# The last eight key tiles weighed in fp32, the worst norm's steps moved behind the last mask addition, and a new table of places

## The chip, the cores and the metric

The kernel runs on the 8 cores of one Trainium2 chip. Each core owns 512 of the 4096 nodes and exchanges nothing with the others. The metric is device microseconds of the slowest core. Each core has TensorE (PE), VectorE (DVE), ScalarE (ACT), GpSimd (POOL) and SyncE (SP), each with a program of its own that runs in order and waits on semaphores.

## The reference

Two graph layers with a residual each, on x of 4096 nodes by 128 features and a weighted adjacency of 4096 by 4096:

```python
h = relu(layernorm(x))
agg = adj @ h                                   # layer 1: message passing and a GRU cell
msg = relu(agg @ W_msg.T + b_msg)
r, z = sigmoid(...), sigmoid(...)               # of msg @ W_ih.T + h @ W_hh.T with biases
n = tanh(i_n + r * h_n)
x = x + (1 - z) * n + z * h
h = relu(layernorm(x))                          # layer 2: attention between the nodes
norm2 = norm(h, axis=1)
cos = beta * (h @ h.T) / (norm2 @ norm2.T + 1e-7)
P = softmax(cos + (1 - adj) * -1e9, axis=1)
x = x + P @ h
```

## The kernel before, in words

**Tiles, blocks and slots.** Nodes come in 32 tiles of 128 and 9 blocks (`BLOCKS = (4, 4, 4, 4, 4, 4, 4, 2, 2)`); a core's own nodes are block 0. Since layer 2 needs the new state of all nodes, every core computes layer 1 for all of them, block after block, and layer 2 for its own 512 rows, with the nodes of a finished block as keys and values. The program is written as a walk over *slots*. In slots 0 to 255 TensorE adds up `agg` (eight slots for each tile of nodes); each later slot is a place in the order alone.

**Aggregation.** The adjacency streams in 64 loads of 1 MB, each of two *pieces*. A piece is either *whole*, that is multiplied in fp32 (L1119), or split: ScalarE rounds it to fp16 (L510), VectorE makes the remainder (`low`, L729), and TensorE takes three fp16 products for one (L1122 to L1124). `WHOLE_LOADS` has a row for each eight loads and names those that are whole beside the first block's.

**A block's GRU.** The gates' products, the sigmoids and the candidate's tanh on ScalarE (L527 to L534), and on VectorE the reset part (L771), the candidate's argument (L778), the kept part (L783), the candidate's part (L789) and the gate (L800). TensorE turns the gate back to rows (L1088), VectorE adds the residual (L812) and takes statistics (L819, L825, L833, L834), ScalarE centres to z (L543) and sums squares (L551). Two inverse square roots, of the variance and of the norm, go together in twelve dependent steps on VectorE (L842 to L860). z turned on TensorE gives the keys, high on ScalarE (L556) and low on VectorE (L884). The values are h on ScalarE (L573), split to fp16 high (L578) and low (L894).

**A tile's attention.** Three fp16 products give its logits (L1212 to L1214; banks alternate, so tile t waits for the addition of tile t-2). VectorE adds the mask (`add_mask`, L916) into one of three buffers `p32` (`PB = 3`); it waits for the mask, the roots of the block, the logits and for tile t-3 to be weighed. ScalarE takes the exponential twice, as fp16 (L584) and as fp32 (L585); VectorE makes the low part (L931) and adds the fp32 probabilities to one sum (L925). TensorE weighs the values with twelve fp16 products (L1227, L1229, L1230). Denominators are products with a column of ones (L1219): the sum of tiles 0 to 27 once, in fp32, and tiles 28 to 31 one by one, as high and low halves. VectorE makes the output (L1036, L1039). One mask product (L903) serves four tiles.

**Worst norm.** The reference adds 1e-7 to the product of two norms. If the largest inverse norm, found in L864 to L880 with a turn on TensorE between, passes a bound, a general path computes layer 2 anew; else that path is skipped.

**What sets the order.** Three tables give each step of a block its distance in slots from the block's last aggregation: `STEP` for blocks 0 to 6, `PRE_STEP` for 7, `LAST_STEP` for 8. A tile's logits have a slot of their own (at least 8 apart up to slot 256 and 4 apart behind it, and not ahead of the block's low keys), and `ADD`, `EXP`, `SUM`, `LOW`, `WEIGH` give the other steps' distances from that. An engine's program is what these places put on it, in slot order, so a step that waits holds up all that stands behind it on its engine. TensorE also has *fillers*, products without use: `EARLY_FILL` ahead of the first message part (L1088), and `LATE_FILL` with pairs of slot behind 256 and count (L1258). SP's queue holds loads and mask loads.

## Time and profile before

| | before |
|---|---|
| median of 3 runs | 336.16 us (335.36 to 379.67) |
| profiled execution | 336.32 us, span 334.8 us (core 0); other cores 331.6 to 334.4 us |
| TensorE products busy | 314.9 us, 94% |
| VectorE busy | 283.7 us, 85% |
| ScalarE busy | 207.3 us, 62% |
| DMA | 76.66 MB, mean 229 GB/s |
| chain that ended last | PE 78%, DVE 7%, issue 5%, DMA 4%, ACT 3% |

A share of busy time is a mean over stages: TensorE's slices are at nine tenths or more from the second to the 36th of 40 and then drop, while DMA has all but ended by the 34th. The end has therefore to be read by itself, in the timeline, with the granted clock of TensorE beside it. The span runs from the first to the last instruction of the slowest core; the execution's own time is a little longer.

### The profile page before, as it was taken

To read this page: it belongs to the slowest core of one execution; us is meant where nothing else is said; L and a number is where in the kernel's file an instruction comes from. 1 tells how busy PE (TensorE), PEld (TensorE's weight loads), DVE (VectorE), ACT (ScalarE), POOL (GpSimd) and SP (SyncE) were. 2 spreads that over 40 slices of the span, in tenths; PEclk is the share of its full clock that TensorE was granted. 3 is DMA by queue.
4 is the path that set the end of the run, shared out by engine and by line. 5 is a ranking of instruction groups with operands and counts; after the bars stand their busy time and mean duration, and the time that the engine had idled before them with its cause. 6 is when DMAs were issued, how large, how long until landed. Compare 5 with 4: busy or idle time off the path is not lost.

```text
span 334.8 us, 6413 instructions; the slowest of 8 cores (331.6 to 334.8 us)
## 1 busy us (share of the span) xinstructions
PE 314.9 (94%) x1735; PEld 181.8 (54%) x1735; DVE 283.7 (85%) x609; ACT 207.3 (62%) x390; POOL 1.2 (0%) x9
## 2 busy tenths in 40 slices
PE   3979999999999999999999999999999999998774
PEld 3745554444444554544445445444454678877763
DVE  3586969786989899889988998899889998888944
ACT  2634543455956884688568865887497747456531
POOL 1000000000000000000000000000000000000000
PEclk9999999999999999999999999999999999999898
DMA  6999888687993789768995899499948980300001
GB/s 157 257 343 342 272 301 253 241 277 256 256 350 144 249 276 333 275 219 266 321 326 197 258 311 347 169 292 311 351 144 291 312 288 4 126 1 3 2 0 37
DMA packets 11413, 76.66 MB, mean 229 GB/s; under 512 B 1520, under 2 KB 1648, under 8 KB 2416
## 3 DMA queue, kind: packets, MB, share of 16 engines
q1 hardware_dynamic: 10944, 76.16, 69.3%
q8 instruction: 16, 0.26, 0.3%
q14 instruction: 21, 0.17, 0.2%
q10 hardware_dynamic: 432, 0.07, 0.1%
HBM read 75.96 MB, written 0.26 MB: 228 GB/s over the span
## 4 chain that ended last, share of the span: by engine, by line
PE 78%; DVE 7%; issue 5%; DMA 4%; ACT 3%; DVEq 1%; SPq 0%; ACTq 0%
PE ps L1119 23%; PE ps L1129 11%; PE ps L1122 9%; PE ps L1124 9%; PE ps L1123 9%; DMA xs<-x_nodes 4%; PE ps L1088 3%; PE ps L1258 2%; PE ps L1212 2%; PE ps L1227 2%; PE ps L1214 2%; PE ps L1213 2%; PE ps L1230 2%; PE ps L1229 2%; PE ps L1148 1%
## 5 line engine op out<-in xcount | busy, mean ns | idle before, releaser
L729 DVE SCALAR_TENSOR_TENSOR split_lo<-adj_ring,split_hi 128x1024 f16<-128x1024 f32 x76 | 91.0, 1217 | 0.6 <-ACT split_hi L510 0.6
L1119 PE MATMUL ps<-adj_ring,h_then_message_parts 128*128 128x512 f32 (+1 forms) x216 | 88.7, 546 | 0.6 <-DVE h_then_message_parts L713 0.6
L510 ACT ACTIVATE split_hi<-adj_ring 128x1024 f16<-128x1024 f32 x76 | 75.2, 1042 | 0.0
L1123 PE MATMUL ps<-split_lo,message_parts_hi 128*128 128x512 f16 (+1 forms) x172 | 60.9, 354 | 0.0
L1124 PE MATMUL ps<-split_hi,message_parts_lo 128*128 128x512 f16 (+1 forms) x172 | 60.9, 354 | 0.0
L1122 PE MATMUL ps<-split_hi,message_parts_hi 128*128 128x512 f16 (+1 forms) x172 | 60.9, 354 | 0.0
L1119 PEld LDWEIGHTS ps<-adj_ring,h_then_message_parts 128*128 128x128 f32 x216 | 39.6, 190 | 31.1 <-issue 28.1
L584 ACT ACTIVATE p_hi<-p,p_bias 128x512 f16<-128x512 f32 x32 | 22.9, 716 | 17.5 <-DVE p L916 17.5
L1123 PEld LDWEIGHTS ps<-split_lo,message_parts_hi 128*128 128x128 f16 x172 | 16.8, 98 | 19.1 <-issue 8.3
L1122 PEld LDWEIGHTS ps<-split_hi,message_parts_hi 128*128 128x128 f16 x172 | 16.8, 98 | 16.6 <-issue 6.0
L916 DVE SCALAR_TENSOR_TENSOR p<-ps,keys_part_of_logits,mask_ring 128x512 f32<-128x512 f32 x32 | 23.9, 746 | 2.1 <-PE ps L1214 1.2
L1124 PEld LDWEIGHTS ps<-split_hi,message_parts_lo 128*128 128x128 f16 x172 | 16.8, 98 | 16.0
L1129 PE MATMUL ps<-msgT,wT 128*128 128x512 f32 (+1 forms) x54 | 23.7, 548 | 1.3 <-ACT zT L530 1.3
L1227 PE MATMUL ps<-xs,p_hi 128*128 128x128 f16 x128 | 23.1, 219 | 0.8 <-DVE p_lo L931 0.8
L1129 PE MATMUL ps<-hT_then_keys,wT 128*128 128x512 f32 (+1 forms) x54 | 23.4, 545 | 0.0
L1230 PE MATMUL ps<-xs,p_lo 128*128 128x128 f16 x128 | 23.1, 219 | 0.0
L1229 PE MATMUL ps<-xs,p_hi 128*128 128x128 f16 x128 | 23.1, 219 | 0.0
L585 ACT ACTIVATE p<-p,p_bias 128x512 f32<-128x512 f32 x32 | 22.6, 707 | 0.0
L931 DVE TENSOR_TENSOR p_lo<-p,p_hi 128x512 f16<-128x512 f32 x32 | 21.9, 684 | 0.3 <-ACT p L585 0.3
L534 ACT ACTIVATE nT<-tT,bias 128x512 f32<-128x512 f32 (+1 forms) x9 | 6.1, 675 | 23.6 <-DVE tT L778 23.6
L925 DVE TENSOR_TENSOR p_sum<-p_sum,p 128x512 f32<-128x512 f32 x28 | 19.1, 684 | 0.0
L543 ACT ACTIVATE z<-x_rest,mean_neg 128x128 f32<-128x128 f32 x28 | 9.1, 391 | 15.8 <-DVE mean_neg L833 15.8
(128 smaller groups left out, 442.5 us busy)
## 6 DMA issues: line engine op xcount, KB each, us to landing
adj_ring<-adj_t SPq DMA_DIRECT2D x62, 1024.0 KB, 9.8
mask_ring<-adj_t SPq DMA_DIRECT2D x8, 1024.0 KB, 7.3
xs<-x_nodes SPq DMA_DIRECT2D x2, 512.0 KB, 10.5
xs<-x_nodes SPq DMA_DIRECT2D x1, 768.0 KB, 15.9
wT<-weights_t SPq DMA_DIRECT2D x1, 384.0 KB, 27.1
xs<-x_nodes SPq DMA_DIRECT2D x1, 256.0 KB, 3.6
out_nodes<-x_rest SPq DMA_DIRECT2D x1, 256.0 KB, 2.5
message_weights_by_rows<-weights_t ACTq DMA_DIRECT2D x1, 64.0 KB, 3.8
```

What stands on the lines that cost most here:

```text
L510: nc.scalar.activation(split_hi[:, split_buffer(n), :], piece(n), ACT.Copy, scale=A_SCALE).then_inc(s_hi, 1)
L584: nc.scalar.activation(p_hi[:, t % PB, :], p32[:, t % PB, :], ACT.Exp, bias=p_bias[:, :], scale=NEG)
L729: nc.vector.scalar_tensor_tensor(out=split_lo[:, split_buffer(n), :], in0=piece(n), scalar=A_SCALE, in1=split_hi[:, split_buffer(n), :], o ...
L916: nc.vector.scalar_tensor_tensor(out=p32[:, t % PB, :], in0=LOG[t % 2], scalar=part[:, t:t + 1], in1=masks(g)[:, t % Q, :], op0=ALU.mult, ...
L1119: last = nc.tensor.matmul(sums, lhsT=u0[:, j, :], rhs=piece(n)[:, part], start=j == 0, stop=j == NT - 1)
L1122: nc.tensor.matmul(sums, lhsT=u0_hi[:, j, :], rhs=hi, start=j == 0, stop=False)
L1123: nc.tensor.matmul(sums, lhsT=u0_hi[:, j, :], rhs=lo, start=False, stop=False)
L1124: last = nc.tensor.matmul(sums, lhsT=u0_lo[:, j, :], rhs=hi, start=False, stop=j == NT - 1)
L1129: return nc.tensor.matmul(dst, lhsT=wT[:, w, :], rhs=rhs, start=start, stop=stop, skip_group_check=True)
L1227: nc.tensor.matmul(sums, lhsT=block_cols(hi, r), rhs=vals_hi[:, t, :], start=t == 0 and r == 0, stop=False, skip_group_check=True)
L1229: nc.tensor.matmul(sums, lhsT=block_cols(hi, r), rhs=vals_lo[:, t, :], start=False, stop=False, skip_group_check=True)
L1230: last = nc.tensor.matmul(sums, lhsT=block_cols(lo, r), rhs=vals_hi[:, t, :], start=False, stop=final, skip_group_check=True)
```

## The change

- Tiles 24 to 31 (blocks 6, 7 and 8, `WHOLE_FROM`) are weighed in fp32: four products with the fp32 probabilities and with unsplit values, instead of twelve. For these tiles the fp16 exponential, the low part and the split of the values go.
- The probabilities of tiles 0 to 24 (`SUMMED = 25`) are summed on VectorE; from tile 25 on denominators are taken on TensorE, in fp32, four products of one column a tile. Tile 24 is still summed.
- The worst norm's steps of block 8 stand behind the last mask addition, its turn ahead of the last weighing, and the choice of path behind the output.
- The three tables of places, the offsets and the fillers are new; tile 30's slot goes from 295 to 291 and tile 31's with it. One load more in all is whole, and others are whole than before.

```diff
--- before.py
+++ after.py
...
-WHOLE_LOADS = ((), (0, 1, 3, 5, 6), (3, 5), (3, 5), (3, 5), (3, 5), (3, 5), (3, 5, 6))
+WHOLE_LOADS = ((3,), (0, 1, 3, 5, 6), (3, 5), (3, 5), (2, 5, 6), (3, 5), (2, 5), (2, 5, 6))
...
-    "msgT": 0, "r, z and hn products": 2, "r, z and hn": 4, "in product": 4, "reset part": 2, "kept part": 8,
-    "candidate's argument": 7, "candidate": 7, "gate": 8, "gru turned": 9, "residual": 9, "norms": 14,
-    "values high": 32, "keys turned": 14, "keys high": 16, "keys low": 13, "values low": 30, "norms kept": 24,
-    "h parts": -1, "centred": 13, "candidate's part": 8, "statistics": 9, "aggregated": 9, "means": 9, "inverse": 13,
-    "inverse's end": 14, "lengths": 15, "values": 28,
+    "msgT": 1, "r, z and hn products": 1, "r, z and hn": 5, "in product": 3, "reset part": 3, "kept part": 7,
+    "candidate's argument": 4, "candidate": 6, "gate": 7, "gru turned": 9, "residual": 9, "norms": 14,
+    "values high": 28, "keys turned": 15, "keys high": 21, "keys low": 14, "values low": 31, "norms kept": 28,
+    "h parts": -4, "centred": 14, "candidate's part": 7, "statistics": 9, "aggregated": 9, "means": 9, "inverse": 12,
+    "inverse's end": 15, "lengths": 15, "values": 27,
-    "h1 normalised": 23, "queries turned": 24, "queries high": 24, "queries low": 25,
+    "h1 normalised": 24, "queries turned": 24, "queries high": 25, "queries low": 25,
-    "msgT": 8, "r, z and hn products": 6, "r, z and hn": 12, "in product": 8, "reset part": 9, "kept part": 9,
-    "candidate's argument": 9, "candidate": 12, "gate": 10, "gru turned": 11, "residual": 12, "norms": 19,
-    "values high": 39, "keys turned": 20, "keys high": 19, "keys low": 21, "values low": 40, "norms kept": 35,
-    "h parts": 4, "centred": 19, "candidate's part": 10, "statistics": 12, "aggregated": 13, "means": 13,
-    "inverse": 18, "inverse's end": 26, "lengths": 29, "values": 33,
+    "msgT": 5, "r, z and hn products": 4, "r, z and hn": 10, "in product": 6, "reset part": 8, "kept part": 8,
+    "candidate's argument": 8, "candidate": 12, "gate": 9, "gru turned": 11, "residual": 11, "norms": 21,
+    "values high": 31, "keys turned": 22, "keys high": 22, "keys low": 22, "values low": 56, "norms kept": 44,
+    "h parts": 4, "centred": 18, "candidate's part": 8, "statistics": 12, "aggregated": 13, "means": 13,
+    "inverse": 17, "inverse's end": 26, "lengths": 36, "values": 31,
-    "msgT": 6, "r, z and hn products": 14, "r, z and hn": 15, "in product": 18, "reset part": 13, "kept part": 14,
-    "candidate's argument": 15, "candidate": 20, "gate": 19, "gru turned": 27, "residual": 20, "norms": 31,
-    "values high": 45, "keys turned": 32, "keys high": 40, "keys low": 38, "values low": 45, "norms kept": 41,
-    "h parts": 14, "centred": 27, "candidate's part": 19, "statistics": 20, "aggregated": 20, "means": 20,
-    "inverse": 29, "inverse's end": 40, "lengths": 41, "values": 43,
+    "msgT": 10, "r, z and hn products": 12, "r, z and hn": 15, "in product": 19, "reset part": 14, "kept part": 14,
+    "candidate's argument": 14, "candidate": 18, "gate": 17, "gru turned": 26, "residual": 18, "norms": 35,
+    "values high": 41, "keys turned": 30, "keys high": 37, "keys low": 34, "values low": 57, "norms kept": 42,
+    "h parts": 7, "centred": 27, "candidate's part": 17, "statistics": 20, "aggregated": 21, "means": 22,
+    "inverse": 34, "inverse's end": 36, "lengths": 42, "values": 40,
-EARLY_FILL, FILL_AFTER = (14, 7, 6), (0,)
-LATE_FILL = ((22, 56), (28, 68), (37, 10), (50, 24), (69, 60))
+EARLY_FILL, FILL_AFTER = (11, 13, 9), (0,)
+LATE_FILL = ((25, 2), (30, 48), (58, 24), (61, 24), (63, 36), (68, 60))
-ADD, EXP, SUM, LOW, WEIGH = 1, 6, 6, 6, 14
+ADD, EXP, SUM, LOW, WEIGH = 1, 6, 8, 6, 17
-SUMMED = NT - R
+SUMMED = 25
+WHOLE_FROM = TILE0[NB - 3]
...
-    FLAG_SLOT = UNITS + LAST_STEP["norms kept"]
...
-                act.wait_ge(s_vl, o)
+                act.wait_ge(s_vl, min(o, block_of(WHOLE_FROM)))
             for r in range(BLOCKS[o]):
-                last = nc.scalar.activation(h1[:, r, :], z1[:, r, :], ACT.Copy, scale=h_scale[:, r:r + 1])
+                value = h1[:, r, :] if TILE0[o] < WHOLE_FROM else xs[:, TILE0[o] + r, :]
+                last = nc.scalar.activation(value, z1[:, r, :], ACT.Copy, scale=h_scale[:, r:r + 1])
...
-            nc.scalar.activation(p_hi[:, t % PB, :], p32[:, t % PB, :], ACT.Exp, bias=p_bias[:, :], scale=NEG)
+            if t < WHOLE_FROM:
+                nc.scalar.activation(p_hi[:, t % PB, :], p32[:, t % PB, :], ACT.Exp, bias=p_bias[:, :], scale=NEG)
...
-            if s in AT["values high"]:
+            if s in AT["values high"] and TILE0[AT["values high"][s]] < WHOLE_FROM:
...
+            dve.wait_ge(s_inv, (INVERSE - 1) * (g + 1))
...
-                dve.wait_ge(s_pl, t - PB + 1)
+                dve.wait_ge(s_pl, min(t - PB + 1, WHOLE_FROM))
...
-            if s in AT["lengths"]:
+            if s in AT["lengths"] and AT["lengths"][s] < NB - 1:
                 norms_high(AT["lengths"][s])
-            if s in AT["norms kept"]:
+            if s in AT["norms kept"] and AT["norms kept"][s] < NB - 1:
                 keep_norms(AT["norms kept"][s])
-            if s in AT["values low"]:
+            if s in AT["values low"] and TILE0[AT["values low"][s]] < WHOLE_FROM:
                 values_low(AT["values low"][s])
             for g in range(NMASK):
                 if s == MASK_SLOT[g]:
                     if g == 0:
                         dve.wait_ge(s_m, 1)
                     mask(g)
-            if s == FLAG_SLOT:
-                worst_of_nodes()
-            if s == FLAG_SLOT + 5:
-                choose_path()
             if s in ADD_AT:
                 add_mask(ADD_AT[s])
-            if s in LOW_AT:
+                if ADD_AT[s] == NT - 1:
+                    norms_high(NB - 1)
+                    keep_norms(NB - 1)
+                    worst_of_nodes()
+            if s in LOW_AT and LOW_AT[s] < WHOLE_FROM:
...
+        choose_path()
...
+        def add_whole(t, probs):
+
+            for r in range(R):
+                last = nc.tensor.matmul(block_cols(OUT, r), lhsT=block_cols(probs, r), rhs=xs[:, t, :], start=False,
+                                        stop=t == NT - 1, skip_group_check=True)
+            return last
+
         def weigh(t):
-            pe.wait_ge(s_vl, block_of(t) + 1)
-            pe.wait_ge(s_pl, t + 1)
+            if t < WHOLE_FROM:
+                pe.wait_ge(s_vl, block_of(t) + 1)
+                pe.wait_ge(s_pl, t + 1)
+            else:
+                pe.wait_ge(s_h1, block_of(t) + 1)
+                pe.wait_ge(s_p, t + 1)
             hi, lo = p_hi[:, t % PB, :], p_lo[:, t % PB, :]
             if t == SUMMED:
                 pe.wait_ge(s_msg, NB)
                 pe.wait_ge(s_sum, SUMMED)
                 add_to_denominators(p_sum, ones, True, False)
             if t >= SUMMED:
-                add_to_denominators(hi, ones16, False, False)
-                last = add_to_denominators(lo, ones16, False, t == NT - 1)
+                if t < WHOLE_FROM:
+                    add_to_denominators(hi, ones16, False, False)
+                    add_to_denominators(lo, ones16, False, False)
+                else:
+                    last = add_to_denominators(p32[:, t % PB, :], ones, False, t == NT - 1)
                 if t == NT - 1:
                     last.then_inc(s_dps, 1)
-            add_weighted(t, hi, lo).then_inc(s_pv, 1)
+            if t < WHOLE_FROM:
+                add_weighted(t, hi, lo).then_inc(s_pv, 1)
+            else:
+                add_whole(t, p32[:, t % PB, :]).then_inc(s_pv, 1)
...
-            if s == FLAG_SLOT + 2:
-                pe.wait_ge(s_worst, 1)
-                pe.wait_ge(s_t, NB)
-                turn(block_cols(GA, 0), m_rep[:, 0, :]).then_inc(s_worst_ps, 1)
             if s in WEIGH_AT:
+                if WEIGH_AT[s] == NT - 1:
+                    pe.wait_ge(s_worst, 1)
+                    pe.wait_ge(s_t, NB)
+                    turn(block_cols(GA, 0), m_rep[:, 0, :]).then_inc(s_worst_ps, 1)
...
```

**VectorE, block 8's GRU.** `tT<-ps,tT` is the candidate's argument, `gT` the gate, L916 (now L920) a mask addition. Before:

```order
L771 SCALAR_TENSOR_TENSOR tT<-rT,qn 128x256
L864 TENSOR_TENSOR norm_t<-ln_va,ln_y 128x2
L903 SCALAR_TENSOR_TENSOR mask_ring<-mask_ring,one_less_own_max 128x2048
L783 SCALAR_TENSOR_TENSOR dT<-zT,hT_then_keys 128x256
L778 TENSOR_TENSOR tT<-ps,tT 128x256
L916 SCALAR_TENSOR_TENSOR p<-ps,keys_part_of_logits,mask_ring 128x512
L931 TENSOR_TENSOR p_lo<-p,p_hi 128x512
L925 TENSOR_TENSOR p_sum<-p_sum,p 128x512
L789 SCALAR_TENSOR_TENSOR tT<-zT,nT 128x256
L800 TENSOR_TENSOR gT<-dT,tT 128x256
L869 TENSOR_TENSOR norm_inv<-norm_t,ln_y 128x2
L916 SCALAR_TENSOR_TENSOR p<-ps,keys_part_of_logits,mask_ring 128x512
```

Of the change:

```order
L907 SCALAR_TENSOR_TENSOR mask_ring<-mask_ring,one_less_own_max 128x2048
L774 SCALAR_TENSOR_TENSOR tT<-rT,qn 128x256
L786 SCALAR_TENSOR_TENSOR dT<-zT,hT_then_keys 128x256
L781 TENSOR_TENSOR tT<-ps,tT 128x256
L920 SCALAR_TENSOR_TENSOR p<-ps,keys_part_of_logits,mask_ring 128x512
L792 SCALAR_TENSOR_TENSOR tT<-zT,nT 128x256
L803 TENSOR_TENSOR gT<-dT,tT 128x256
L815 SCALAR_TENSOR_TENSOR x_rest<-ps,xs 128x256
L920 SCALAR_TENSOR_TENSOR p<-ps,keys_part_of_logits,mask_ring 128x512
L822 BN_STATS stats<-x_rest 128x6 x2
```

The mask product, which stood between the reset part and the kept part, is now ahead of both; tile 28's addition stays between argument and gate with no low part or sum behind it, and tile 29's goes from ahead of the residual to between residual and statistics.

**TensorE, from the turn of block 8's gate (`ps<-ident,gT`) to the turn of z and tile 30's logits.** L1258 (now L1283) is a filler. Before, with the rest of tile 28's twelve products and then the turn of z behind these rows:

```order
L1088 MATMUL ps<-ident,gT 128x128 x2
L1258 MATMUL ps<-q_hi 128x128 x68
L1219 MATMUL ps<-ones,p_sum 128x1 x4
L1219 MATMUL ps<-ones,p_hi 128x1 x4
L1219 MATMUL ps<-ones,p_lo 128x1 x4
L1227 MATMUL ps<-xs,p_hi 128x128
L1229 MATMUL ps<-xs,p_hi 128x128
L1230 MATMUL ps<-xs,p_lo 128x128
```

Of the change:

```order
L1283 MATMUL ps<-q_hi 128x128 x2
L1096 MATMUL ps<-ident,gT 128x128 x2
L1227 MATMUL ps<-ones,p 128x1 x4
L1245 MATMUL ps<-xs,p 128x128 x4
L1283 MATMUL ps<-q_hi 128x128 x48
L1096 MATMUL ps<-ident,z 128x128 x2
L1227 MATMUL ps<-ones,p 128x1 x4
L1245 MATMUL ps<-xs,p 128x128 x4
L1220 MATMUL ps<-q_hi,hT_then_keys 128x512
L1221 MATMUL ps<-q_lo,hT_then_keys 128x512
L1222 MATMUL ps<-q_hi,hT_then_keys 128x512
```

The turn of z has tile 27's weighing and 48 fillers ahead of it, where it had 68 fillers, the denominators of the sum and tile 28's weighing; tile 28's weighing now stands between the turn and tile 30's logits.

**VectorE, the last two additions and the worst norm.** Before, with the choice of path and the last low part behind these rows and ahead of the output:

```order
L916 SCALAR_TENSOR_TENSOR p<-ps,keys_part_of_logits,mask_ring 128x512
L864 TENSOR_TENSOR norm_t<-ln_va,ln_y 128x2
L869 TENSOR_TENSOR norm_inv<-norm_t,ln_y 128x2
L874 TENSOR_REDUCE worst_norm_inv<-norm_inv 128x1
L875 TENSOR_SCALAR own_max_repeated<-ident,worst_norm_inv 128x128
L916 SCALAR_TENSOR_TENSOR p<-ps,keys_part_of_logits,mask_ring 128x512
L894 TENSOR_TENSOR xs<-h,xs 128x2x128
L931 TENSOR_TENSOR p_lo<-p,p_hi 128x512
```

Of the change:

```order
L920 SCALAR_TENSOR_TENSOR p<-ps,keys_part_of_logits,mask_ring 128x512 x2
L868 TENSOR_TENSOR norm_t<-ln_va,ln_y 128x2
L873 TENSOR_TENSOR norm_inv<-norm_t,ln_y 128x2
L878 TENSOR_REDUCE worst_norm_inv<-norm_inv 128x1
L879 TENSOR_SCALAR own_max_repeated<-ident,worst_norm_inv 128x128
L1040 RECIPROCAL denominators_inverted<-ps 128x4
L1043 SCALAR_TENSOR_TENSOR x_rest<-ps,denominators_inverted,x_own 128x128 x4
L883 TENSOR_REDUCE worst_norm_inv<-ps 128x1
L884 TENSOR_SCALAR eps_counts_flag<-worst_norm_inv 128x1
```

The two additions are now neighbours, the worst norm's four steps follow the second, no low part or split of values is left, and the two steps that choose the path (L883, L884) stand behind the output (L1043).

## Rows read from the trace of the kernel before

**Rows 1.** Spans of two cores, with mean granted clock.

```profile
core 0: 334.8 us, clock 0.990
core 1: 331.7 us, clock 0.996
```

**Rows 2.** Busy by stretch: length; PE, PEld, DVE, ACT, POOL; PEclk, DMA share, GB/s.

```profile
240.00:260.00 20.00, 20.00 (x97) 9.87 (x95) 18.51 (x42) 14.93 (x31) 0.00 (x0) 1.00 0.70 240
310.00:315.00 5.00, 3.26 (x52) 2.96 (x50) 4.70 (x11) 2.43 (x5) 0.00 (x0) 0.97 0.00 0
315.00:320.00 5.00, 5.00 (x63) 5.00 (x62) 3.75 (x17) 2.45 (x8) 0.00 (x0) 0.69 0.01 3
```

**Rows 3.** Timeline, VectorE, blocks 7 and 8: start, us, instruction [idle before, releaser].

```profile
299.19 0.17 DVE L842 TENSOR_SCALAR ln_va<-n 128x2 f32<-128x2 f32 x1
...
300.27 0.75 DVE L916 SCALAR_TENSOR_TENSOR p<-ps,keys_part_of_logits,mask_ring 128x512 f32<-128x512 f32 x1 [0.30 <-PE ps L1214]
...
307.93 2.29 DVE L903 SCALAR_TENSOR_TENSOR mask_ring<-mask_ring,one_less_own_max 128x2048 f32<-128x2048 f32 x1
...
310.47 0.42 DVE L778 TENSOR_TENSOR tT<-ps,tT 128x256 f32<-128x256 f32 x1
...
313.26 0.42 DVE L800 TENSOR_TENSOR gT<-dT,tT 128x256 f32<-128x256 f32 x1 [0.17 <-DVE tT L789]
...
314.63 0.42 DVE L812 SCALAR_TENSOR_TENSOR x_rest<-ps,xs 128x256 f32<-128x256 f32 x1
```

**Rows 4.** Chain of waits, five of its pieces: start us, us, what.

```profile
34.31 3.44 PE ps L1119 x8
...
47.27 0.89 PE ps L1148 x8
...
75.87 0.22 PE ps L1122
...
314.46 5.42 PE ps L1258 x68
...
322.71 0.56 PE ps L1258 x10
```

**Rows 5.** Timeline, VectorE and TensorE, block 8's roots, keys and last additions.

```profile
318.19 0.17 DVE L842 TENSOR_SCALAR ln_va<-n 128x2 f32<-128x2 f32 x1 [0.18 <-ACT rT L551]
...
319.71 1.00 PE L1219 MATMUL ps<-ones,p_sum 128*128 128x1 f32 x8
...
320.58 0.24 PE L1219 MATMUL ps<-ones,p_hi 128*128 128x1 f16 x4
...
320.67 0.16 DVE L851 TENSOR_TENSOR ln_t<-ln_t,ln_va 128x4 f32<-128x4 f32 x1
...
321.45 0.39 PE L1088 MATMUL ps<-ident,z 128*128 128x128 f32 x2
...
322.42 0.42 DVE L884 SCALAR_TENSOR_TENSOR hT_then_keys<-ps,hT_then_keys 128x256 f16<-128x256 f32 x1 [1.58 <-ACT hT_then_keys L556]
...
324.24 0.75 DVE L916 SCALAR_TENSOR_TENSOR p<-ps,keys_part_of_logits,mask_ring 128x512 f32<-128x512 f32 x1 [0.92 <-PE ps L1214]
...
326.18 0.75 DVE L916 SCALAR_TENSOR_TENSOR p<-ps,keys_part_of_logits,mask_ring 128x512 f32<-128x512 f32 x1 [0.17 <-issue]
```

**Rows 6.** Timeline, VectorE, the output.

```profile
330.56 1.13 DVE L1039 SCALAR_TENSOR_TENSOR x_rest<-ps,denominators_inverted,x_own 128x128 f32<-128x128 f32 x4 [0.51 <-PE ps L1230]
```

**Rows 7.** Groups by line and shape: count, busy us, mean ns, idle before.

```profile
L931 DVE TENSOR_TENSOR p_lo<-p,p_hi 128x512 f16<-128x512 f32 x32 | 21.9, 684 | 0.3 <-ACT p L585 0.3
...
L584 ACT ACTIVATE p_hi<-p,p_bias 128x512 f16<-128x512 f32 x32 | 22.9, 716 | 17.5 <-DVE p L916 17.5
...
L1219 PEld LDWEIGHTS ps<-ones,p_sum 128*128 128x128 f32 x8 | 1.0, 192 | 0.0
```

**Rows 8.** Timeline, a middle block's mask addition and its candidate's product.

```profile
268.26 0.74 DVE L916 SCALAR_TENSOR_TENSOR p<-ps,keys_part_of_logits,mask_ring 128x512 f32<-128x512 f32 x1
...
268.49 1.02 PE L1129 MATMUL ps<-msgT,wT 128*128 128x512 f32 x2
```

22 lines of the change are left out of this document (15 added, 7 removed).

## The prediction

> **What bounds the kernel now.** I began with the cores: in the profiled execution core 0 ends last, at 334.8 us, core 1 three microseconds earlier and at a higher mean clock [rows 1]. The execution's own time is 336.32 us, so 1.52 lies around the span; it stands 0.16 above the median of 336.16, and the sum below is made against 336.32.
>
> Then the busy time by stage. While the adjacency streams, TensorE has no idle time: 20.00 of 20 us in the first row of [rows 2], beside VectorE with 18.51. From 310 to 315 it is turned round: VectorE 4.70 of 5, TensorE 3.26. From 315 to 320 TensorE's 5.00 are bought at a granted clock of 0.69. So there are two stages with different limits: the body, up to the last aggregation at about 298, is the sum of TensorE's products; the last 37 us are a chain through the last blocks, in which VectorE's order decides.
>
> The timeline of that end shows where it is long. Block 7's square roots begin at 299.19; the candidate's argument of block 8 comes at 310.47, behind a mask product of 2.29, and block 8's gate at 313.26 [rows 3]. The roots of block 8 begin at 318.19 and go by 0.28 a step, nine steps up to 320.67; then VectorE stands for 1.58, because the high keys are late. They wait for the turn of z at 321.45, which stands in TensorE's queue behind 68 fillers and a denominator [rows 4, 5]. The last two mask additions come at 324.24 and 326.18, with the worst norm's steps between them, and the output at 330.56 [rows 5, 6].
>
> **What TensorE gets.** An fp32 product of 512 columns takes 0.86 (eight pieces, four products, in 3.44); an fp16 one 0.22; one of 128 columns 0.056 in fp16 (ten in 0.56), 0.22 in fp32 (four in 0.89) [rows 4]. One more load of four column tiles is whole: 4 x (0.86 - 3 x 0.215) = **+0.86** in the body, on its bound. The two splits it saves on ScalarE and VectorE lie under TensorE. The six early fillers more stand ahead of TensorE's first wait for a message part and cost nothing; were that wait gone, six pieces at 0.11 (eight in 0.89) would cost 0.7.
>
> A tile's weighing goes from twelve fp16 products (0.67) to four fp32 ones, 0.89. The fp32 denominators of the earlier sum took 0.87 (319.71 to 320.58), the fp16 pairs 0.2 [rows 5]. No row shows either with probabilities as the stationary operand. The cheapest would be as fp16: four products 0.22, denominators 0.17. The dearest is a weight load of 192 ns for each of the eight pieces, not hidden [rows 7]: 1.54 for each. I take 0.88 and 0.87, the rows of the same shape: **1.75 per tile** from tile 25 on. The Trainium skill, "Perfetto Trace Analysis", section Engine Utilization, counts TensorE's peak at half for FP32_LOW_HIGH; if these products ran so, a product of 128 columns would take twice 0.056, four of them 0.45, and the walk below would end at about 330.9 us. The row has 0.89, so I go by the row.
>
> **What VectorE and ScalarE lose.** Eight low parts at 0.68 and eight high exponentials at 0.72, three summations of the low parts' shape and the splits of the last three blocks' values [rows 7]. Not all is gain: only what stood between two links of the chain counts. So I walk the new order through the end, with the old durations, and compare.
>
> Block 7's gate is no longer behind a mask product, but the body ends 0.86 later and the addition of tile 24 (0.75) now stands ahead of block 7's statistics. I set the start of block 7's roots at 299.9, 0.7 later than before. From there, with steps of 0.28, additions of 0.7 and 0.3 for the waits ahead of an addition [rows 3], tile 25's addition is at 301.7, tile 26's at 304.0 and tile 27's at 305.9; the low parts and sums that stood between (four of 0.68) are gone. The mask follows to 308.7, the candidate's argument comes at 309.4: **1.1 earlier** than before.
>
> Behind it a wait decides. Tile 28's addition needs buffer 25 back, so tile 25 weighed. TensorE's logits of tile 29 wait for tile 27's addition (306.6) and end at 307.3; the candidate's product 307.8, the old sum's denominators 0.87, tile 25 1.75: 310.4. The addition begins at 310.6, and the candidate's part and the gate are queued behind it: gate at 311.7, residual at 312.8 against 314.63, **1.8 earlier**. Tile 29's addition (0.7) now stands between residual and statistics, and its exponential ahead of centring, which takes back 0.4: block 8's roots begin at 316.8 against 318.19.
>
> TensorE meanwhile weighs 26 (312.2), turns the gate (312.6), weighs 27 (314.4), runs 48 fillers (2.7, to 317.0) and turns z by 317.2, where before it was 321.45. The high keys are there at 317.8, ahead of the low keys' place in VectorE's queue at 318.3. The 1.58 of standing go. Tile 30's logits stand behind tile 28's weighing (319.0) and end at 319.6; the roots end at 320.2. So tile 30's addition begins at 320.5 against 324.24, **3.7 earlier**.
>
> Now TensorE is late next: it weighs 29 (321.4) ahead of tile 31's logits (322.0), so tile 31's addition is at 322.3. Its only exponential ends at 324.0. The worst norm's steps, now behind that addition, take 1.0 and its turn stands ahead of the last weighing; with tile 30 weighed by 324.1 the turn is at 324.3 and the weighing from 324.4 to 326.2. The output starts at 326.5 against 330.56: **4.1 earlier**. The flag is chosen behind the output, two short operations of some 0.5, while the store runs; from the output's start to the span's end there are 4.2 [rows 6], so that costs nothing, and without that cover 0.5. The sum: 334.8 - 4.1 + 1.52 = **332.3 us**.
>
> In the body the steps move by a slot or two. TensorE's distance between the gates' products and the candidate's product stays two aggregation steps with one logit, so I expect no wait there. VectorE has some 1.5 us in 20 of slack [rows 2], and the candidate's argument now stands earlier in its queue, ahead of a split; I cost that at nothing as long as the slack holds, and at 3.0 without it (rival 3).
>
> **Rivals.** (1) *The clock falls in the end.* Before, TensorE was idle for 1.74 of the five microseconds from 310 on, and in the next five the clock was the lower of its two levels for a part (0.69 in the mean): 68 fillers took 5.42 where 0.056 each makes 3.8, so 1.6 [rows 2, 4]. The change leaves 50 fillers in the end, and a denominator product streams one column. If it falls ahead of the turn of z, the keys come 1.7 later, the roots wait again, and the time is 332.3 + 1.7 = 334.0. Against it: TensorE has work nearly without a gap from 306.7 on in my walk. The Trainium skill, "TensorE: Matmul & The Clock Gate", section Why this matters for your kernels, tells one to leave no long idle gap between bursts of matmuls, or the clock halves; this execution's two rows from 310 to 320 agree.
>
> (2) *TensorE becomes the bound of the end, slower than before.* If the fp32 weights are not loaded under the products, a weighing with denominators costs 3.1. Place: the queue from the candidate's product (307.8) on, seven such tiles, the old sum's denominators, 2.7 of fillers and two logits. With w a tile the last weighing ends at about 307.8 + 7.5w + 4.3; it reaches the old 330.3 at w = 2.4, and from there on the change loses. At 3.1 it ends at 335.4, 5.1 later than before: some 341.4 us. Against it stands that in the old sum's row eight loads and pieces took 0.87 together, though one lasts 192 ns [rows 5, 7].
>
> (3) *The body gives it back.* VectorE now comes to the candidate's argument straight from an addition, in each of six middle blocks. Where a block shows both, the addition ended at 269.00 and the product at 269.51 [rows 8]: 0.5 a block. If its splits then come late and TensorE waits for them, 6 x 0.5 = 3.0 of the 4.1 are given back: 335.3. For it: VectorE is at 18.51 of 20 [rows 2]. Against: 0.5 in a block of some 34 us lies within that slack, and the extra whole load takes two splits from VectorE.
>
> (4) *fp32 is cheaper than its rows*, or the clock stays up on all cores where it fell before: down to 329.5, by 1.0 at tile 28's buffer and 1.8 at the last two weighings.
>
> **Numbers.** My forecast, 332.3 with 331 to 333.5 around it for the steps of the walk, has 0.57. Rival 1 has 0.21, 2 has 0.05, 3 has 0.08 and 4 has 0.09. The range takes in the forecast, rival 1, a part of 3 and most of 4: 330.0 to 335.5. About 2% is what a measurement of this kernel can tell from no change, that is 329.4 and 342.9. Below lies only a part of rival 4 and an underrated chain: 0.08. Above lies the far end of rival 2: 0.03. Within: 0.89.
>
> **What would show it.** Right: the last aggregation some 0.9 later; the first fp32 weighing with denominators near 1.75; the low keys of block 8 without a wait of over 0.3; tile 28's addition waiting for TensorE's weighing of tile 25; the two last additions about 1.8 apart; output some 4 ahead of the old. Wrong: half clock between 310 and 325, TensorE idle in the body for lack of low parts, or tile 28's addition waiting for nothing.

## The result: 1.4% slower

The changed kernel takes 339.97 us in the median (339.59 to 340.96), the kernel before 335.76: a ratio of 1.0140, 95% interval 1.0112 to 1.0167, so slower beyond the noise. Here and below, medians are over all executions, while ratios and intervals leave out the few that ran in a slower state of the chip, such as the 379.67 of the kernel before. Forecast were 332.3 and a range of 330.0 to 335.5: faster by 1%, and it came slower.

The spans of four cores, from the profiled execution (340.25 us), show that there are two kinds of core now:

```profile
core 0: 333.7 us, clock 0.994
...
core 2: 333.5 us, clock 0.992
...
core 5: 338.7 us, clock 0.971
core 6: 338.0 us, clock 0.971
```

Six of the eight cores are at 336.0 to 338.7, at a lower mean clock; cores 0 and 2 end 5 us ahead of the slowest. Before, the slowest core stood three behind core 1 [rows 1].

Busy time by stretch on core 5, the slowest, in the columns of [rows 2]:

```profile
240.00:260.00 20.00, 20.00 (x106) 10.03 (x106) 18.42 (x41) 14.87 (x31) 0.00 (x0) 1.00 0.72 238
310.00:315.00 5.00, 5.00 (x27) 4.94 (x26) 1.91 (x4) 0.72 (x1) 0.00 (x0) 0.50 0.01 2
315.00:320.00 5.00, 5.00 (x45) 4.94 (x44) 2.55 (x15) 2.11 (x7) 0.00 (x0) 0.60 0.00 0
```

The stretch from 240 to 260 is as it was. From 310 to 315 VectorE, which was the bound (4.70 of 5), is down to 1.91, and TensorE is busy for all of the five, at 0.50: the lower of its two levels, 1.2 GHz, throughout. The chain of waits of core 5 tells what it did (start, us, what):

```profile
306.96 1.68 PE ps L1227 x16
308.64 1.72 PE ps L1245 x8
310.36 1.50 PE ps L1227 x8
311.86 1.92 PE ps L1245 x8
...
314.42 1.50 PE ps L1227 x8
315.92 1.92 PE ps L1245 x8
317.83 3.28 PE ps L1283 x48
...
323.77 0.79 PE ps L1227 x8
324.55 1.00 PE ps L1245 x8
```

L1227 are the fp32 denominators, L1245 the fp32 weighing. Sixteen one-column pieces in a row (the sum's and tile 25's) take 1.68; behind them the clock is at half, and a tile costs 1.50 + 1.92 where it costs 0.79 + 1.00 at 323.77. (Core 7 fell one tile later, in tile 26's weighing.) By the granted clock of half-microsecond stretches it was at half from about 308.7 to 319, when it came back under the 48 fillers: some ten microseconds.

On core 0, where the clock stayed up, VectorE's timeline can be laid beside the walk of the prediction:

```profile
299.53 0.17 DVE L845 TENSOR_SCALAR ln_va<-n 128x2 f32<-128x2 f32 x1 [1.77 <-ACT rT L551]
...
308.48 0.42 DVE L781 TENSOR_TENSOR tT<-ps,tT 128x256 f32<-128x256 f32 x1
309.88 0.75 DVE L920 SCALAR_TENSOR_TENSOR p<-ps,keys_part_of_logits,mask_ring 128x512 f32<-128x512 f32 x1 [0.98 <-PE ps L1245]
...
311.48 0.42 DVE L803 TENSOR_TENSOR gT<-dT,tT 128x256 f32<-128x256 f32 x1 [0.53 <-DVE tT L792]
312.86 0.42 DVE L815 SCALAR_TENSOR_TENSOR x_rest<-ps,xs 128x256 f32<-128x256 f32 x1 [0.95 <-PE ps L1096]
...
316.99 0.17 DVE L845 TENSOR_SCALAR ln_va<-n 128x2 f32<-128x2 f32 x1 [1.71 <-ACT rT L551]
...
318.51 0.42 DVE L888 SCALAR_TENSOR_TENSOR hT_then_keys<-ps,hT_then_keys 128x256 f16<-128x256 f32 x1
...
320.87 0.75 DVE L920 SCALAR_TENSOR_TENSOR p<-ps,keys_part_of_logits,mask_ring 128x512 f32<-128x512 f32 x1 [0.39 <-DVE h_scale L863]
322.76 0.75 DVE L920 SCALAR_TENSOR_TENSOR p<-ps,keys_part_of_logits,mask_ring 128x512 f32<-128x512 f32 x1 [1.14 <-PE ps L1222]
...
327.15 1.13 DVE L1043 SCALAR_TENSOR_TENSOR x_rest<-ps,denominators_inverted,x_own 128x128 f32<-128x128 f32 x4 [0.82 <-PE ps L1245]
328.19 0.28 DVE L883 TENSOR_REDUCE worst_norm_inv<-ps 128x1 f32<-128x128 f32 x1
328.58 0.15 DVE L884 TENSOR_SCALAR eps_counts_flag<-worst_norm_inv 128x1 int32<-128x1 f32 x1
```

Tile 28's addition waits 0.98 for tile 25's weighing, the low keys wait for nothing (1.58 in [rows 5]), the last two additions are 1.89 apart, the output starts 3.4 sooner than in [rows 6]. Yet the span ends at 333.7, only 1.1 sooner: the output ends at 328.28, the flag comes at 328.73, and 5.0 follow it. On core 5 the output starts at 332.26:

```profile
332.26 1.13 DVE L1043 SCALAR_TENSOR_TENSOR x_rest<-ps,denominators_inverted,x_own 128x128 f32<-128x128 f32 x4 [1.73 <-PE ps L1245]
```

**Three pieces.** A core's span falls into the *body* (up to the end of the last aggregation product), the *tail* (from there to the start of the output) and the *end*. Each is a difference of rows of the timeline, for each core of the one profiled execution of a kernel; "middle" is the mean of the fourth and fifth of the eight bodies. The tail of a core whose clock stays up repeats to some hundredths, which makes it a precise gauge; medians are over all executions, and each ratio is to the kernel before that was run beside it (medians 335.0 to 335.8).

| kernel | body, middle | tail, clock up (cores) | tail, longest | end | median us | ratio to before, interval |
|---|---|---|---|---|---|---|
| before | 296.87 | 30.86 to 30.90 (5) | 32.50 | 4.1 to 4.3 | 335.76 | 1 |
| changed | 297.92 | 28.65 (2) | 33.87 | 6.3 to 6.9 | 339.97 | 1.0140 (1.0112, 1.0167) |
| x1_flag_ahead | 297.85 | 28.65 (3) | 32.53 | 4.0 to 4.3 | 336.76 | 1.0050 (1.0019, 1.0082) |
| x2_fill_instead | 298.09 | 28.70 (8) | 28.71 | 6.2 to 6.8 | 335.38 | 1.0001 (0.9987, 1.0014) |
| x3_sums28 | 297.76 | 28.91 to 29.01 (4) | 29.82 | 6.3 to 6.7 | 336.58 | 1.0037 (1.0021, 1.0053) |
| x4_fill_between | 297.80 | 29.42 (7) | 30.32 | 6.5 to 7.6 | 336.35 | 1.0038 (1.0020, 1.0055) |
| y1_ahead_between | 298.19 | 29.42 (8) | 29.49 | 4.0 to 4.2 | 333.98 | 0.9975 (0.9940, 1.0010) |
| y2_ahead_sums_fill | 297.69 | 28.93 (3) | 35.48 | 4.0 to 5.8 | 340.02 | 1.0130 (1.0082, 1.0178) |
| y3_ahead_between_end | 297.95 | 29.45 (8) | 29.50 | 4.0 to 4.1 | 334.04 | 0.9981 (0.9949, 1.0013) |
| z1_before_one_column | 296.69 | none | 33.49 | 4.0 to 5.0 | 336.78 | 1.0041 (1.0025, 1.0058) |
| y4_all | 297.91 | 29.68 (2) | 31.36 | 4.0 to 4.9 | 336.67 | 1.0048 (1.0026, 1.0070) |
| w1_old_places | 296.45 | 33.81 (8) | 33.82 | 4.0 to 4.3 | 337.32 | 1.0061 (1.0042, 1.0080) |
| w4_before_filled | 296.96 | 30.87 (8) | 30.87 | 4.0 to 4.4 | 334.50 | 0.9988 (0.9970, 1.0007) |
| v1_weigh_sooner | 297.87 | 28.67 to 28.77 (8) | 28.77 | 4.0 to 4.3 | 333.14 | 0.9937 (0.9915, 0.9959) |
| v2_old_loads | 299.51 | 28.59 to 28.71 (8) | 28.71 | 4.0 to 4.1 | 334.97 | 0.9988 (0.9970, 1.0007) |
| v3_old_loads_steps | 300.52 | 28.69 (8) | 28.72 | 4.0 to 4.3 | 336.14 | 1.0021 (1.0007, 1.0036) |
| v4_old_body | 296.58 | 29.27 (7) | 30.49 | 4.0 to 4.5 | 333.40 | 0.9937 (0.9920, 0.9955) |

Read against the row of the kernel before, the change makes the body 1.05 longer, the undisturbed tail 2.2 shorter, the end 2.3 longer, and costs six cores 3.6 to 5.2 of clock.

### The profile page after: what moved, and what is told of

The parts are those of the page before. It is cut to its first block, busy times and chain, and to the rows that moved or that the text cites. A ratio compares the mean times of both kernels' runs of the same rounds, so it can differ in the third digit from the quotient of the medians.

```text
span 338.7 us, 6127 instructions; the slowest of 8 cores (333.5 to 338.7 us)
## 1 busy us (share of the span) xinstructions
PE 321.6 (95%) x1621; PEld 188.8 (56%) x1621; DVE 273.2 (81%) x593; ACT 198.3 (59%) x377; POOL 1.2 (0%) x9
## 4 chain that ended last, share of the span: by engine, by line
PE 79%; DVE 8%; issue 5%; ACT 4%; DMA 1%; DVEq 1%; ACTq 0%
PE ps L1127 24%; PE ps L1137 10%; PE ps L1132 8%; PE ps L1130 8%; PE ps L1131 8%; PE ps L1096 5%; PE ps L1245 3%; PE ps L1227 2%; PE ps L1156 2%; PE ps L1220 2%; PE ps L1222 2%; PE ps L1221 2%; DVE mask_ring L907 1%; PE ps L1238 1%; PE ps L1235 1%
## 5 line engine op out<-in xcount | busy, mean ns | idle before, releaser
L1127 PE MATMUL ps<-adj_ring,h_then_message_parts 128*128 128x512 f32 (+1 forms) x224 | 92.2, 549 | 0.6 <-DVE h_then_message_parts L716 0.6
L732 DVE SCALAR_TENSOR_TENSOR split_lo<-adj_ring,split_hi 128x1024 f16<-128x1024 f32 x74 | 89.0, 1216 | 0.3 <-ACT split_hi L510 0.3
L1132 PE MATMUL ps<-split_hi,message_parts_lo 128*128 128x512 f16 (+1 forms) x168 | 59.4, 354 | 0.0
L1130 PE MATMUL ps<-split_hi,message_parts_hi 128*128 128x512 f16 (+1 forms) x168 | 59.4, 354 | 0.0
L1131 PE MATMUL ps<-split_lo,message_parts_hi 128*128 128x512 f16 (+1 forms) x168 | 59.4, 354 | 0.0
L586 ACT ACTIVATE p_hi<-p,p_bias 128x512 f16<-128x512 f32 x24 | 17.1, 713 | 22.9 <-DVE p L920 22.9
L920 DVE SCALAR_TENSOR_TENSOR p<-ps,keys_part_of_logits,mask_ring 128x512 f32<-128x512 f32 x32 | 23.9, 746 | 4.4 <-PE ps L1245 1.7
L907 DVE SCALAR_TENSOR_TENSOR mask_ring<-mask_ring,one_less_own_max 128x2048 f32<-128x2048 f32 x8 | 18.3, 2282 | 0.0
L1235 PE MATMUL ps<-xs,p_hi 128*128 128x128 f16 x96 | 17.3, 219 | 0.0
L1237 PE MATMUL ps<-xs,p_hi 128*128 128x128 f16 x96 | 17.3, 219 | 0.0
L1238 PE MATMUL ps<-xs,p_lo 128*128 128x128 f16 x96 | 17.3, 219 | 0.0
L929 DVE TENSOR_TENSOR p_sum<-p_sum,p 128x512 f32<-128x512 f32 x25 | 17.1, 683 | 0.0
```

The source lines that it names most:

```text
L732: nc.vector.scalar_tensor_tensor(out=split_lo[:, split_buffer(n), :], in0=piece(n), scalar=A_SCALE, in1=split_hi[:, split_buffer(n), :], o ...
L907: nc.vector.scalar_tensor_tensor(out=masks(g), in0=masks(g), scalar=-1.0, in1=m_bc[:, :].unsqueeze(1).broadcast_to([P, Q, CH]), op0=ALU.ad ...
L920: nc.vector.scalar_tensor_tensor(out=p32[:, t % PB, :], in0=LOG[t % 2], scalar=part[:, t:t + 1], in1=masks(g)[:, t % Q, :], op0=ALU.mult, ...
L1127: last = nc.tensor.matmul(sums, lhsT=u0[:, j, :], rhs=piece(n)[:, part], start=j == 0, stop=j == NT - 1)
L1130: nc.tensor.matmul(sums, lhsT=u0_hi[:, j, :], rhs=hi, start=j == 0, stop=False)
L1131: nc.tensor.matmul(sums, lhsT=u0_hi[:, j, :], rhs=lo, start=False, stop=False)
```

## The experiments

**The end: x1_flag_ahead.** The choice of path goes back ahead of the output.

```diff
-        dve.wait_ge(s_dps, 1)
-        output(s_pv, s_o)
         choose_path()
+        dve.wait_ge(s_dps, 1)
+        output(s_pv, s_o)
```

> The two steps that choose the path go back ahead of the output; nothing else. Theory 'flag': of the changed kernel's end, 2.3 us are the choice of path behind the output (on core 0 the output ends at 328.28, the flag at 328.73 and the span at 333.7, 5.4 behind the output; before, 3.1 behind it). Then the end of the span stands 3.1 behind the output's end on every core and the time falls by 2.3, from 340.0 to 337.7. Rival: the engines' ends are long for another reason (the store, the half clock at the very end); then nothing changes and the time stays at 340.0. The clock falls on most cores as in the changed kernel under both.

The end is 4.0 to 4.3 on all eight cores, as before the change: "flag" holds, and "another reason" falls. The time fell by 3.2, more than the 2.3; in this execution the clock fell on fewer cores ahead of 320 (1, 4, 5 and 6), which the edit does not touch. A cleaner price comes from x4 to y1 below, which differ in this edit alone: 336.35 to 333.98, 2.4 (2.1 by their ratios).

**The clock: x2_fill_instead, x3_sums28, x4_fill_between.** x2 leaves out the denominators of tiles 25 to 30 and puts fillers in their place; x3 takes denominators back to VectorE; x4 puts fillers between them.

```diff
 x2: tiles 25 to 30 (and the sum begins at 1)
-                    last = add_to_denominators(p32[:, t % PB, :], ones, False, t == NT - 1)
+                    keep_busy_late(16)
 x3:
-SUMMED = 25
+SUMMED = 28
 x4: ahead of each one-column product of tiles 25 to 31
+                        keep_busy_late(1)
```

> The denominators of tiles 25 to 30 are left out; 16 fp16 fillers of 128 columns (16 x 0.056 = 0.9 us) stand in place of each tile's four fp32 products of one column (0.81 to 0.89), and the sum begins at 1 so that it is never 0. Theory 'columns': the clock falls since TensorE, though busy by the record, streams hardly any columns in the one-column products. Then the granted clock stays 1.00 on all cores from 306 to 326 and all spans come to some 333.7 as on core 0 of the changed kernel: 335.2 us. Rival 'fp32 weighing': the fp32 products of 128 columns, or what stands ahead of 308, cost the clock; then it falls at 308 to 309 on most cores as before and the time stays at 340.

> SUMMED goes from 25 back to 28: tiles 25 to 27 are summed on VectorE, TensorE has 12 one-column products fewer between 307 and 314, and the sum's product moves to tile 28's weighing. Theory 'columns': the fall at 308 is gone on all or most cores; TensorE saves 3 x 0.85 = 2.6 there, VectorE pays 3 x 0.68 in the chain of block 8; time 334 to 336. Rival 'fp32 weighing': the fall stays, 8 to 9 us of half clock behind 308, time 338 to 340.

> One filler of 128 columns ahead of each of the one-column products of tiles 25 to 31: 28 fillers more, at 0.056 each 1.6 us on TensorE. Theory 'columns': the fillers give the columns, the clock stays at 1.00 from 306 on and the time is 335.2 + up to 1.6 = 335.2 to 336.8, though more work is done. Rival 'fp32 weighing' (or any theory by which more work only costs time): the fall stays and the time rises from 340 to 341 or 342.

Busy time by stretch on core 5, first of x2_fill_instead, then of the changed kernel:

```profile
309.00:312.00 3.00, 2.44 (x31) 2.15 (x29) 1.51 (x3) 0.72 (x1) 0.00 (x0) 1.00 0.01 3
312.00:315.00 3.00, 3.00 (x48) 2.99 (x46) 2.18 (x10) 1.14 (x3) 0.00 (x0) 1.00 0.03 5
```

```profile
309.00:312.00 3.00, 3.00 (x16) 3.00 (x16) 1.08 (x2) 1.00 (x2) 0.00 (x0) 0.50 0.00 0
312.00:315.00 3.00, 3.00 (x17) 2.94 (x16) 0.83 (x2) 0.10 (x1) 0.00 (x0) 0.50 0.01 3
```

In x2 TensorE even stands for 0.56 of the first three microseconds, and the clock is 1.00; in the changed kernel it is busy for all three, and the clock is 0.50. All eight tails of x2 are 28.7, the undisturbed tail of the changed kernel, with the fp32 weighing still there. So "fp32 weighing" falls, and what the fall needs here is told: the run of one-column products. x4 confirms it from the other side: with 28 products more to do the time falls by 3.6, and one core of eight loses its clock, for 3.5 us. In x3 the fall at 308 is gone on all cores, as expected, but four lose the clock anew at 311 to 312, for 3 to 4 us, behind a gap of 2.47 that TensorE then has ahead of the turn of the gate.

**The same products elsewhere: z1_before_one_column and y2_ahead_sums_fill.** In the kernel before, 15 one-column products take the place of 56 fillers; in the changed one, the run of denominators moves to tile 28's weighing and the gap ahead of it is filled.

```diff
 z1, at LATE_FILL's offset 22:
-                    keep_busy_late(n)
+                    for _ in range(15):
+                        nc.tensor.matmul(DEN[:, P:P + 1], lhsT=ident[:, :], rhs=ones[:, :], ...)
 y2, with SUMMED = 28 and the choice of path ahead of the output:
-LATE_FILL = ((25, 2), (30, 48), ...)
+LATE_FILL = ((25, 40), (30, 48), ...)
```

> The kernel before with one edit: its 56 fillers at offset 22 (56 x 0.056 = 3.1 us) become 15 fp32 products of one column (15 x 0.205 = 3.1 us), which write where nothing is read. TensorE is busy for the same time in the same place. 'Columns': the clock falls at about 308 to 312 on most cores and stays down until the 68 fillers, as in the changed kernel; time 338 to 341 against 335.6. Rival 'only idle time or the fp32 weighing costs the clock': the same falls on two or three cores as before, time 335 to 336.

> The choice of path ahead of the output, tiles 25 to 27 summed on VectorE (SUMMED = 28), and 40 fillers instead of 2 in the gap of 2.47 us that TensorE then has ahead of the turn of block 8's gate. 'Columns': the fall at 310 to 316, which x3_sums28 still had on half of its cores behind that gap, is gone on nearly all; 336.6 - 2.3 for the flag - 0.7 for the falls = 333.6 us. Rival 'the gap is not what made it fall': 334.3 with falls as in x3_sums28.

Timeline of TensorE, core 0 of z1: the one-column pieces, and the 68 fillers behind the turn of the gate, which took 5.42 in [rows 4].

```profile
306.76 3.46 PE L1279 MATMUL ps<-ones,ident 128*128 128x1 f32 x30
...
313.07 6.40 PE L1258 MATMUL ps<-q_hi 128*128 128x128 f16 x68
```

All eight cores of z1 fall to half, at 309 to 312, where three did before; the tails are 31.7 to 33.5. So in the kernel before, where nothing is weighed in fp32, the one-column products bring the fall about as well. Its own falls on three cores are another matter: they come behind TensorE's gaps of 0.82 and 0.92, which are still there in z1 (0.65 and 0.72 on core 0), and w4 below fills them. The time rose by 1.5 only (335.26 beside it), less than expected, as the 68 fillers bring the clock back before the logits of the last tiles.

y2 missed its 333.6 by six. The gap is filled and no core falls behind it, so the gap did belong to x3's falls; but five cores fall at 316 to 320 instead, just behind the sum's and tile 28's sixteen one-column pieces. The chain of core 6, which fell first and stayed at half to the end:

```profile
315.24 2.23 PE ps L1227 x16
317.47 1.92 PE ps L1245 x8
...
320.66 1.50 PE ps L1227 x8
322.16 1.92 PE ps L1245 x8
```

Here no filler follows that brings the clock back, and the longest tail is 35.48. Yet the same sixteen pieces stand in the same place in x3, and there no core falls behind them up to the output. Core 2 of x3, TensorE's timeline and its busy time by stretch, at a granted clock of 1.00:

```profile
315.56 1.02 PE L1227 MATMUL ps<-ones,p_sum 128*128 128x1 f32 x8
316.44 1.03 PE L1227 MATMUL ps<-ones,p 128*128 128x1 f32 x8
317.33 1.14 PE L1245 MATMUL ps<-xs,p 128*128 128x128 f32 x8
```

```profile
314.00:320.00 6.00, 5.57 (x52) 4.95 (x50) 2.79 (x17) 2.25 (x9) 0.00 (x0) 1.00 0.00 0
```

So a run of one-column products can bring the fall about and does not have to; what decides it is not shown by these runs.

**Both repairs: y1_ahead_between, y3_ahead_between_end, y4_all.** y1 is x1 and x4 together; y3 has eight fillers more ahead of the worst norm's turn (`LATE_FILL = ((25, 2), (30, 48), (56, 8))`); y4 is y2 with a filler ahead of every one-column product, the sum's too.

> The two edits together: the choice of path ahead of the output, and a filler ahead of each one-column product of tiles 25 to 31. If the two losses add up (flag 2.3, clock the rest), the time is that of x4_fill_between less 2.3: 336.4 - 2.3 = 334.1 us, 0.4% under the kernel before. Rival: in x4_fill_between the flag was hidden already or the clock falls anew in other places; then 336 us.

> y1_ahead_between with eight fillers more in TensorE's wait of 0.35 to 0.48 ahead of the worst norm's turn. If the half clock that some cores get at 328 reaches back to the last weighing, the fillers put it off on some of them and the time is 0 to 0.7 under y1_ahead_between; if it comes behind the last weighing, nothing changes.

> Choice of path ahead of the output, tiles 25 to 27 summed on VectorE, TensorE's gap ahead of the gate's turn filled with 40 fillers, and a filler ahead of every one-column product, the sum's too (20 fillers among 20 products). 'Columns': y2_ahead_sums_fill lost its clock at 316 to 318 behind 16 one-column products in a row; with a filler ahead of each that fall goes. Its cores without a fall ended at 330.2 to 330.3; with at most 20 x 0.056 = 1.1 more the spans are 330.5 to 331.5 and the time 332.0 to 333.0. Rival 'the order of VectorE or the idle gaps make it fall': falls as in y2_ahead_sums_fill, 336 to 340.

The two losses add up: y1 is at 333.98, and all eight tails are 29.4. y3 is the same: the half clock at 328 comes behind the last weighing. y4 misses its 332 to 333 by four: five cores fall again at 317 to 319, for some 3.5 us and not for seven. So fillers among the products did not keep the fall away where the sum and a whole tile follow the turn of z, though they did in y1; why is open.

**What the change gives without the clock: w4_before_filled and w1_old_places.** The kernel before gets 26 fillers where TensorE waits; y1 gets back all the old tables.

```diff
 w4:
-LATE_FILL = ((22, 56), (28, 68), (37, 10), (50, 24), (69, 60))
+LATE_FILL = ((22, 68), (27, 14), (28, 68), (37, 10), (50, 24), (69, 60))
 w1: WHOLE_LOADS, STEP, QUERY_STEP, PRE_STEP, LAST_STEP, EARLY_FILL, LATE_FILL
     and the offsets (1, 6, 6, 6, 14) of the kernel before
```

> The kernel before with 26 fillers more, where TensorE waits: 68 instead of 56 at offset 22, and 14 ahead of the turn of block 8's gate (gaps of 0.82 and 0.92 on core 1). If the gain that was forecast was in truth the repair of a lost clock on the slowest core (core 0 334.8, core 1 without that fall 331.7), the falls at 312 to 318 go from all cores and the time is that of the undisturbed cores, 331.5 to 332 + 1.5 = 333.0 to 333.5, without any of the change. Rival: fillers delay the chain or do not hold the clock; 335 to 336.

> y1_ahead_between with the tables of places, the whole loads, the offsets and the fillers of the kernel before: what is left of the change is the fp32 weighing, the denominators on TensorE from tile 25 on and the worst norm behind the last addition. If the new places bring the gain, the time is 2 to 3 over y1_ahead_between (334.0): 336 to 337. If the work taken from VectorE and ScalarE brings it, 334 to 334.5.

w4 has the undisturbed tail of 30.87 on all eight cores: the 32.50 of core 0, against which I had computed the gain, was 1.6 of lost clock that 26 fillers repair by themselves. Its time fell by 0.6 (from the 335.14 beside it) and not by 2, since the slowest core is then one with a long body (the bodies of one execution differ by 0.8 to 2.7 us); that difference is not beyond its interval. w1 is 3.3 over y1: its body is 1.7 shorter, but its tail of 33.81 is 4.4 longer, and even 2.9 longer than the old weighing had in the same places (w4). So in the old places the fp32 weighing, with its denominators, the 28 fillers among them (1.6) and the worst norm behind the last addition, costs time; the new places pay for it. TensorE is the bound there: on core 0 it is busy for 25.00 of the 25 us from 300 to 325, with the old fillers, some 7 us, in its queue. How much is theirs and how much the fp32 products' this run does not tell.

**TensorE at the end: v1_weigh_sooner.** y1 with tiles 28 and 29 weighed earlier.

```diff
-LATE_FILL = ((25, 2), (30, 48), ...)
+LATE_FILL = ((25, 2), (30, 13), (40, 24))
+    WEIGH_AT = {{NT - 4: UNITS + 29, NT - 3: UNITS + 34}.get(t, s): t for s, t in WEIGH_AT.items()}
```

> y1_ahead_between with tile 28's weighing ahead of the turn of z in place of 35 of the 48 fillers there, tile 29's between that turn and tile 30's logits, tile 31's logits right behind those of 30, and 24 fillers behind them, where TensorE then waits. Theory 'TensorE is the bound of the end': in y1_ahead_between it runs without a gap from the turn of z to the last weighing, apart from 0.35 ahead of the worst norm's turn, so one weighing less there (1.97) lets tile 31's addition follow that of 30 (0.75 behind it instead of 2.3) and the output begin 1.2 to 1.6 sooner: 334.0 - 1.4 = 332.6 us, 0.8% under the kernel before, as long as the clock holds. Rival 'VectorE's chain of roots is the bound': the output comes when tile 30's addition, its exponential and two weighings allow, 0 to 0.4 sooner: 333.6 to 334.0. Rival 'clock': falls behind 316 on several cores, 335 to 337.

VectorE's timeline, core 1: the last two additions follow one another, and the output.

```profile
320.92 1.41 DVE L922 SCALAR_TENSOR_TENSOR p<-ps,keys_part_of_logits,mask_ring 128x512 f32<-128x512 f32 x2 [0.39 <-DVE h_scale L865]
...
327.11 1.13 DVE L1045 SCALAR_TENSOR_TENSOR x_rest<-ps,denominators_inverted,x_own 128x128 f32<-128x128 f32 x4 [0.82 <-PE ps L1247]
```

The tail is 28.67 on seven cores and 28.77 on the eighth, 0.75 under y1 and not 1.2 to 1.6: tile 31's addition no longer waits, but two exponentials and two weighings still follow in turn. This version is at 333.14, 0.63% under the kernel before (0.9915 to 0.9959), and beats both. Against w4, the kernel before with its own clock repaired (0.9988), some 0.5% are left.

**The body: v2_old_loads, v3_old_loads_steps, v4_old_body.** v1 with the old `WHOLE_LOADS`; that with the old places of blocks 0 to 6; that with the old distances and early fillers, for tiles 0 to 23:

```diff
+    SUM_AT = {s if t >= WHOLE_FROM else s - 2: t for s, t in SUM_AT.items()}
+    WEIGH_AT = {s if t >= WHOLE_FROM else s - 3: t for s, t in WEIGH_AT.items()}
-EARLY_FILL, FILL_AFTER = (11, 13, 9), (0,)
+EARLY_FILL, FILL_AFTER = (14, 7, 6), (0,)
```

> v1_weigh_sooner with the whole loads of the kernel before. If the whole load more is what made the body longer, the last aggregation ends 0.86 sooner in the median of the cores (297.9 to 297.05) and the time falls by as much, 333.1 to 332.3. If VectorE's two splits more come late, the body stays or grows: 333.1 to 334.

> v2_old_loads with the places of blocks 0 to 6 of the kernel before as well. If the places cost nothing, as the prediction had it, the body is that of v2_old_loads within 0.2. If they cost what is left of the rise, the last aggregation ends at 296.4 to 296.9 and, with the tail kept at 28.7, the time is 331.6 to 332.0. The tail may lose some of its 28.7, since tile slots of block 6 move by one.

> v3_old_loads_steps with the old distances of sum (6) and weighing (14) for tiles 0 to 23 and the old early fillers. If these made TensorE wait for the gate, its waits of 5.3 us in the middle blocks go, the last aggregation ends at 296.5 to 296.9 on the middle core, and with a tail of 28.7 and an end of 4.1 the slowest core comes to some 331 and the time to 331.5 to 332.5, under v1_weigh_sooner (333.1). If block 7's places are the reason, the body stays at 300 and the time at 336.

v2 has one whole load fewer, and two others are in their old places. The body does not shrink by 0.86; it grows by 1.6. v3 missed its 331.6 to 332.0 by four: the body grew by another 1.0. What TensorE waited for between 20 and 298, core 1 (us in total, times, longest), first of v2, then of v4:

```profile
PE ps L1098 <- DVE gT L805: 3.2, 5, 0.7
```

```profile
PE ps L1100 <- issue: 0.9, 5, 0.2
...
PE ps L1100 <- DVE gT L807: 0.4, 1, 0.4
```

L1098 and L1100 are the turn. With the new places and the old loads, TensorE waits for VectorE's gate in five blocks, 3.2 in all; v1 has one such wait of 0.6, and the 2.6 between them are nearly the 0.86 and 1.6. v3 has 5.3 of such waits; in v4 0.4 is left and the body is at 296.58, so it was the distances of sum and weighing (or the early fillers, which this run does not tell apart), not the places of the blocks alone. v4 pays with a tail of 29.27 and with a core that loses its clock, and comes out level with v1.

## Why the prediction was wrong

Against the slowest core of the kernel before, the forecast had the body +0.86, the tail from 32.50 to 27.6, the end as it was: 330.7. The slowest core came to 338.7. Of these 8.0:

1. **The clock, 5.2: rival 1's price and its chance.** The mechanism was named and given 0.21, at a price of 1.7, taken from the 1.6 that one fall had cost before. It was set aside by the argument that TensorE has work nearly without a gap. That step failed: the clock fell while TensorE was busy (5.00 of 5.00 on core 5), behind 16 fp32 pieces of one column (the cause by x2, x4 and z1), and in front of weighings, of which each with its denominators then costs 1.6 more; it came back only under the next fillers. On core 5 tile 25's weighing lost 0.7, tiles 26 and 27 1.6 each and the 48 fillers 0.6, 4.6 of the 5.2. Why six cores fell and two did not stays open. That a denominator product streams one column stood in the text; its weight did not. The Trainium skill, "TensorE: Matmul & The Clock Gate", section Why this matters for your kernels, asks for no long idle gap between bursts of matmuls; x3's falls, behind a gap of 2.47, are nearest to that, while the two rows from 310 to 320, which the prediction took for agreement, hold gaps of only 0.82 and 0.92. The fall of the changed kernel came otherwise: the stretch with a gap of 0.56 (x2) kept its clock and the one without any lost it.
2. **The end, 2.2.** "From the output's start to the span's end there are 4.2 [rows 6], so that costs nothing" treated the flag as hidden by the store. The end of the span follows the flag too, by some 5.0; it had been early enough to be covered before (328.32 on core 0, with the output's end at 331.69). The cover was checked for the two operations and not for what waits for the flag.
3. **The walk, 1.05.** From the body's end to the output it had 27.6 and core 0 took 28.65. Up to tile 28's addition it was even 0.3 long (11.7 for 11.38); from that addition to the residual it gave 2.2 and 2.98 were taken, with VectorE idle for 0.53 ahead of the gate and for 0.95 ahead of the residual; the other 0.6 is spread over the steps from the residual to the output, 0.2 of it behind the last addition. The order of events, tile 28's wait, the low keys and the additions were as foretold: at twelve points of the walk its times and the measured ones are within 1.0.
4. **The body, -0.5 on the slowest cores,** as they were not the same cores; in the middle it was 1.05 for 0.86. The size was nearly right and the account was not: v2 shows that the new table of whole loads buys off waits for the gate of 1.6 more than it costs. That is near to rival 3, in which TensorE waits for a late VectorE, but at the gate and not at the splits.
5. **1.75 for a tile's weighing with denominators** was right: 0.79 + 1.00. The range's lower end, fp32 cheaper than its rows, did not come, nor did rival 2's weights that are not hidden.

Beside these the reference was badly chosen. The forecast of -4.1 was made against core 0, one of three cores of the profiled execution whose clock had fallen; against the others (30.86) the walk as it came true gains 2.2, and body and end take back 1.05 and 2.3. Without a fall on either side the change would have cost some 1.1, an estimate from these three.
